# Start of a fused gated-MLP kernel: x loaded from a second queue, the second token tile normalised on ScalarE, two matmuls reordered and two idle ones added

**Trace summary.** One profiled execution on the slowest core, in us unless ns is written; L12 is line 12 of the kernel. 1 busy time (PEld: TensorE's weight loads), 2 busy tenths in 40 slices (PEclk: granted clock), 3 DMA queues, 4 the chain that ended last, 5 costly groups with the idle time before them and its releaser, 6 DMA issues.

```text
span 397.2 us, 5706 instructions; the slowest of 8 cores (396.6 to 397.2 us)
## 1 busy us (share of the span) xinstructions
PE 382.7 (96%) x2321; PEld 339.4 (85%) x2321; DVE 280.9 (71%) x399; ACT 246.2 (62%) x249; POOL 230.2 (58%) x101
## 2 busy tenths in 40 slices
PE   6899999999999999999999999999949999999995
PEld 6688888988888999999999999988838878888884
DVE  4889341379799887969997997999999545435204
ACT  3494434588687759978869988898731434443400
POOL 1778447487866855757755748745770543454323
PEclk9699999999999999999999999999988999999999
DMA  7966555565655655656555656665533645665502
GB/s 204 318 196 215 179 183 175 199 200 178 204 147 198 202 176 165 202 164 194 174 167 178 187 170 202 164 208 180 191 106 107 201 169 160 209 182 191 160 0 106
DMA packets 20186, 70.62 MB, mean 178 GB/s; under 512 B 2240, under 2 KB 2496, under 8 KB 20160
## 3 DMA queue, kind: packets, MB, share of 16 engines
q1 hardware_dynamic: 20160, 70.26, 56.3%
HBM read 69.21 MB, written 1.05 MB: 177 GB/s over the span
## 4 chain that ended last, share of the span: by engine, by line
PE 81%; DVE 12%; DMA 2%; ACT 2%; issue 2%; SPq 1%; DVEq 0%
PE ps L410 9%; PE ps L409 9%; PE ps L408 9%; PE ps L424 9%; PE ps L425 9%; PE ps L426 9%; PE ps L479 8%; PE ps L480 8%; PE ps L481 8%; DVE below L825 3%; DMA w_raw<-w_ag 2%; PE ps L350 2%; DVE ranks L863 1%; DVE w_lo L745 1%; PE ps L438 1%
## 5 line engine op out<-in xcount | busy, mean ns | idle before, releaser
L681 POOL TENSOR_TENSOR w_lo<-w_raw,w_hi 128x1024 fp32r<-128x1024 f32 (+1 forms) x90 | 225.2, 2517 | 152.4 <-ACT w_hi L551 152.4
L551 ACT ACTIVATE w_hi<-w_raw 128x1024 fp32r<-128x1024 f32 (+1 forms) x131 | 135.3, 1049 | 83.3 <-DMA w_raw<-wd_a 35.0
L424 PE MATMUL ps<-xnT,w_hi 128*128 128x256 f32 x344 | 97.0, 282 | 0.0
L426 PE MATMUL ps<-xnT,w_lo 128*128 128x256 f32 x344 | 96.5, 281 | 0.0
L425 PE MATMUL ps<-xnT,w_hi 128*128 128x256 f32 x344 | 96.5, 280 | 0.0
L825 DVE TENSOR_SCALAR_CACHE_REDUCE below<-keys,cand 128x2752 uint8<-128x2752 f32 x31 | 95.2, 3070 | 0.0
L745 DVE TENSOR_TENSOR w_lo<-w_raw,w_hi 128x1024 fp32r<-128x1024 f32 (+1 forms) x41 | 71.5, 1762 | 14.8 <-ACT w_hi L551 14.7
L605 ACT ACTIVATE signs<-keys,cand 128x2752 bf16<-128x2752 f32 x31 | 80.0, 2580 | 0.5 <-DVE cand L836 0.5
L410 PE MATMUL ps<-w_hi,xnT 128*128 128x512 f32 (+1 forms) x176 | 65.5, 372 | 0.0
L426 PEld LDWEIGHTS ps<-xnT,w_lo 128*128 128x128 f32 x344 | 65.3, 190 | 0.0
L409 PE MATMUL ps<-w_lo,xnT 128*128 128x512 f32 (+1 forms) x176 | 65.2, 371 | 0.0
(11 more groups left out here) (108 smaller groups left out, 386.8 us busy)
## 6 DMA issues: line engine op xcount, KB each, us to landing
w_raw<-w_b SPq DMA_DIRECT2D x43, 512.0 KB, 3.5
w_raw<-wd_b SPq DMA_DIRECT2D x22, 512.0 KB, 3.5
w_raw<-wd_a SPq DMA_DIRECT2D x22, 512.0 KB, 4.6
w_raw<-w_ag SPq DMA_DIRECT2D x20, 512.0 KB, 3.7
w_raw<-w_au SPq DMA_DIRECT2D x20, 512.0 KB, 3.4
x_res<-x SPq DMA_DIRECT2D x4, 256.0 KB, 5.9
w_raw<-w_ag_rest SPq DMA_DIRECT2D x2, 384.0 KB, 3.1
w_raw<-w_au_rest SPq DMA_DIRECT2D x2, 384.0 KB, 3.1
```

The costliest lines, as they stand in the source:

```text
L424: pe.matmul(dst, hi, xnT[:, 0, k, :], start=(k == 0), stop=False)
L426: ins = pe.matmul(dst, lo, xnT[:, 0, k, :], start=False, stop=(k == KC - 1))
L551: act.activation(w_hi[q][:, 0:w], w_raw[q][:, 0:w], ACT.Copy).then_inc(hi_act, 1)
L681: pool.tensor_tensor(w_lo[q][:, 0:w], w_raw[q][:, 0:w], w_hi[q][:, 0:w].bitcast(F32), ALU.subtract).then_inc(lo_pool, 1)
```

**Timings so far.**

| | before |
|---|---|
| time, median of 3 | 400.14 us (399.65 to 400.42) |
| profiled execution, its own time | 398.98 us |
| its span, slowest core | 397.2 us |
| span of the other cores | 396.6 to 397.1 us |
| TensorE busy | 382.7 us (96%) |
| VectorE, ScalarE, GpSimd busy | 280.9, 246.2, 230.2 us |
| mean granted TensorE clock | 0.982 to 0.991 |

**Computes.**

```python
xn = layernorm(x)                          # x: (4, 512, 1024), eps 1e-5
# branch A
s = silu(xn @ w_gate.T)                    # 2752 features
s = where(|s| among the 1376 smallest of its row, 0, s)
s = (s * (xn @ w_up.T)) @ w_down.T
# branch B
y = (silu(xn @ W_gate.T) * (xn @ W_up.T)) @ W_down.T
out = x + s * silu(y)
```

**Patch.** x's four loads are issued by ACT at the start of its list, while SP issues weights alone. ACT normalises token tile 1 as `rstd * x + shift`, with a new value `shift = -mean * rstd` from VectorE; tile 0 stays on VectorE. VectorE does the low part of tile 0's first half ahead of the first statistics of tile 1. In TensorE's list, low x by high w of weight tile 0 stands ahead of high x by low w, and two matmuls whose result is overwritten stand ahead of the first product. (In the reordered pair `product(t, m, x_half, w)`: x_half 0 is high x.)

```diff
+COVER_UP = 2
...
-            def load_x(t):
-                for half in range(2):
-                    cols = slice(half * BANK, (half + 1) * BANK)
-                    sp.dma_start(x_res[:, t, cols], x_v[:, t, cols]).then_inc(x_landed[2 * t + half], 16)
-
-            load_x(0)
             for m in range(TILES):
                 q = m % RING
-                if m == 1:
-                    load_x(1)
...
                 turn_x(0)
                 high(0)
+                for n in range(COVER_UP):
+                    pe.matmul(ps[:, 1, n * P:(n + 1) * P], ident[:, :], ident[:, :], start=True, stop=True)
                 product(0, 0, 0, w_hi, first=True)
+                product(0, 0, 1, w_hi)
                 weights(0)
                 product(0, 0, 0, w_lo)
-                product(0, 0, 1, w_hi)
...
+            def x_norm(t):
+
+                act.wait_ge(ln_step, NT * LN_STEPS + 1)
+                for half in range(2):
+                    cols = slice(half * BANK, (half + 1) * BANK)
+                    act.activation(xn[:, t, cols], x_res[:, t, cols], ACT.Identity, bias=shift[:, 0:1], scale=rstd[:, t:t + 1]).then_inc(xn_normed, 1)
...
+            for t in range(NT):
+                for half in range(2):
+                    cols = slice(half * BANK, (half + 1) * BANK)
+                    act.dma_start(x_res[:, t, cols], x_v[:, t, cols]).then_inc(x_landed[2 * t + half], 16)
             act.wait_ge(consts, 1)
...
             hi(2)
+            x_norm(1)
             x_high(1, 0)
...
+                if t == 1:
+
+                    ln(dve.tensor_scalar(shift[:, :], mean_var[:, t, 0:1], rstd[:, one], -1.0, ALU.mult, ALU.mult))
+                    return
...
             norm_apply(0)
+            x_low(0, 0)
             norm_stats(1, 0)
-            x_low(0, 0)
             ln(norm_stats(1, 1))
```

**Effect.** New time over old: 1.0089, so slower.

The changed kernel takes 403.94 us, median of 4 runs, beside 400.28 us for the one before: 1.0089 times the time, 95% interval 1.0068 to 1.0111. By that ratio it is slower by 3.6 us, where 1.1 us less was forecast. The profiled execution took 403.36 us; its slowest core spans 401.5 us (before 397.2). Medians in us are over all runs of a kernel, while ratios, intervals and the differences taken from them leave out runs in which some cores had a clearly lower granted clock (one of these four, at 447.12 us, and three of the eleven with x in 4 KB rows), and for the kernel with GpSimd held, where every run had such cores, single cores at 0.97 or more are compared.

The account below looks back on a forecast made before the run. The prediction took the start of the first slab's last 34 matmuls, set by token tile 1, as the bound, with tile 0's matmuls next. Earlier transposes gain 1.1 us: 400.1 less 1.1 is 399.0 us, range 397.6 to 400.4.

Parts of the forecast that it names:

- how much later x's first tile lands: Start of the kernel: x shares transfers with weights, so its first tile's second half lands an estimated 0.5 to 2 us later.
- just this stretching: Token tile 1 in the kernel before: its two normalising operations take 4.26 us on VectorE beside GpSimd's subtractions.
- weight tile 0, being sooner, hides part of x's delay: Start of the kernel: part of x's 0.5 to 2 us delay is hidden because weight tile 0 comes sooner.
- What moves the first slab does move the end: Moving the start of the first slab's last 34 matmuls should move the kernel's end by as much.
- 1.3 was the estimate: Token tile 1: ACT should normalise its two 128x512 halves in an estimated 1.3 us.
- The forecast of 1.1 us: Tile 1's transposes start near 16.8 instead of 17.5 us and no longer wait midway: 1.1 us gained at the end.
- The next limit: Once tile 1 is early, the end of tile 0's 14 matmuls limits; reordering them is worth about 0.9 us.
- The rival it named: x's first tile lands 3 us or more later, transposes come after 18.2 us: 400.9 us; slower overall 0.10.
- The other way it named: Idle matmuls keep TensorE's full clock through tile 0, for a gain near 2.5 us; no chance of its own given.

**Why the prediction was wrong.**

**The main cause.** x's first tile came late, because its packets had to share the transfer engines with weights that TensorE couldn't use before x was there. With x's four loads put back in the weights' queue, and all else of the change kept, the kernel took 398.68 us in place of 403.94; with only those loads moved, the kernel before went from 400.04 to 404.71 us. In the profiled core the second half of the tile was read at 10.17 us, 4.3 us later than before (on the eight cores at 9.3 to 10.3 us, before at 4.2 to 5.9). That ScalarE's queue is not slow of itself was shown by holding the weights until the tile had landed: its second half was read at 5.14 us on the slowest core, and the kernel took 400.44 us.

**The step that failed: how much later x's first tile lands.** The prediction put the second half of that tile 0.5 to 2 us later, because x would share the transfers with weights, and gave no working for the size; it was 4.3 us. The trace shows the two queues served about one packet for one (284 to 312 packets between 2 and 9 us), x's being rows of 2 KB and the weights' rows of 4 KB, so x had 31% of the bytes. With each tile of x loaded as one transfer of 4 KB rows it had 47%, landed at 5.9 to 8.9 us, and the kernel took 402.33 us: so the short rows are one part of the delay, and the lost place at the head of the queue is the larger one. The Trainium skill, "DMA: Bandwidth & Descriptors", section "Queues, rings and completion order", says that each transfer engine "round-robins between the queue rows it has work for, at *packet* granularity"; the trace agrees as far as its counts go, which stay level, with packets in the profile of about one row (1.9 and 3.7 KB on average); the order within one transfer engine no row shows. Before, x's halves stood ahead of the weights in one queue.

**A term that was missing: GpSimd beside the first normalisation.** Weight tile 0 now lands before x is ready, so ScalarE rounds it at once and GpSimd begins its subtraction at 12.47 us, in the middle of VectorE's normalising (12.30 us on). Those two operations took 3.03 us instead of 1.00. With GpSimd held until they were done they took 1.00 us again, and TensorE's second slab, the work behind the first 48 matmuls, began at 28.5 us instead of 30.7 (median of four cores at a clock of 0.97 or more). In time this is known only from those cores' spans, 1.7 us shorter. The prediction had read just this stretching in the kernel before, at token tile 1 (4.26 us beside GpSimd's subtractions), and moved that tile to ScalarE to escape it, but didn't ask whether tile 0 would meet the same neighbour. Its sentence that weight tile 0, being sooner, hides part of x's delay has the sign wrong here: that tile's early arrival made the collision possible, worth about 2 of the 5 us that the loads cost in the changed kernel.

**What was right.** What moves the first slab does move the end: the second slab began 4.3 us later at the median core, and the kernel took 3.6 us more. The other parts do gain: with x's loads put back, 1.4 us (400.04 to 398.68 us), with tile 1 normalised on ScalarE in 1.5 us (1.3 was the estimate) and its transposes over at 17.5 us where they ended at 18.86. The forecast of 1.1 us was net of a small delay of x, so that the two figures are close says little. The next limit was also another: the prediction took it to be tile 0's matmuls at half clock, as on the slowest core before (0.50 from 11 to 17 us). With the loads put back the slowest core had a granted clock of 1.00 from 13 us on, and its last four matmuls of tile 0 waited for weight tile 2 until 15.43 us; on five of the eight cores that tile's transfer is on the chain. How that gain divides between the reordering, the idle matmuls and ScalarE's normalising was not tried.

**The rival it named.** A landing 3 us or more later was named as the way to a slower kernel, with transposes of tile 1 after 18.2 us and 400.9 us in all. The mechanism is the one that happened; the size was too small, since those transposes began at 22.4 us: the collision, and 0.85 us of idle matmuls that now stood on the path, were not in it (what the idle matmuls cost by themselves was not tried). The prediction gave slower a chance of 0.10. The other way it named, idle matmuls that keep the full clock, didn't come: TensorE had nothing to do from 5.8 to 12.9 us in the changed kernel, and the granted clock was 0.50 from 8 to 21 us.

**What to carry to other kernels.**

A queue's order is a priority: giving it up for x's loads cost 4.7 us here. Before moving an urgent load to a second queue, count what will be in flight beside it, and in packets, not bytes: a load with short rows beside one with long rows gets the smaller share. If it must move, hold the other queue until it has landed, which brought the changed kernel back to 400.44 us, or at least give it rows as long (402.33 us). And when the order of arrival changes, ask which operations now overlap that didn't before: here the weight that came early let GpSimd begin in the middle of a normalisation that everything waited for.

**What the runs showed that I had not expected.**

VectorE's operation wasn't just slowed beside GpSimd's; it ended only when GpSimd's had ended. The second normalising half (0.55 us alone) began about 12.76 us; GpSimd's subtraction ran from 12.47 to 15.05 us; VectorE's ended at 15.33 us, 0.28 us later, after 2.57 us. GpSimd's took 2.58 us where it took 2.35 with VectorE out of the way, and it had begun while VectorE's first half was running, so it seems to have waited too. The changed kernel's trace of that tile: operation, count, shortest, median and longest in ns.

```profile
L731 DVE TENSOR_SCALAR xn<-x_res,mean_var,rstd x2: 546/1558/2570, 12.3 to 12.8; 128x512 f32<-128x512 f32 x2
```

And with GpSimd held, by the trace of core 6 of that run:

```profile
L733 DVE TENSOR_SCALAR xn<-x_res,mean_var,rstd x2: 544/546/547, 12.0 to 12.5; 128x512 f32<-128x512 f32 x2
```

The Trainium skill, "SBUF — State Buffer", section "Who interferes with whom", says that a VectorE instruction in a 2-port mode, or one with two SBUF inputs, contends with GpSimd for a shared port pair, and that whoever issues first holds the pair for the whole instruction while the other is blocked. The order and the ends in the trace fit that; which mode this operation ran in no row shows. Transfers into the same memory ran in both kernels and stretched nothing: the operation took 0.55 us in the run where GpSimd alone was held.
